# Eight-core four-layer network: barriers inside the local-attention block replaced by waits, and its work reordered across stages

## The diff under test

13 of the 14 inner barriers go; only the one behind the last feed-forward stays. In their place stand waits on the events of single steps, and the order on each engine is new:

- The scores of units 0 and 1 stand on TensorE around the last chunk's norm. Chunks 0 and 1 of batch 1 are projected, squared and multiplied between the last units of batch 0's attention, and chunks 0 and 1 of the next layer between the last steps of the feed-forward.
- Batch 0's output product runs inside batch 1's projections, in the two spare banks that the value tiles use; `turns_of` lists who has them in turn. The tiles' order is one chunk later.
- Batch 1's output products, the shift, and the layer norm of the feed-forward run in and behind the last units of batch 1's attention. The shift is cut into batch 0 (`shift_first`, after unit 2) and two halves of batch 1 (`shift_second`).
- The hidden values have two slots instead of one. The second part of the rotary products, the inverse norms, the hidden values and the Gelu results lie in other buffers. The down product of block n stands behind the wide product of block n + 1. The inverse deviation of block 3 stands between the Gelu groups of blocks 1 and 2.
- SyncE fetches by the events of single steps: the rest of layer 1's weights behind the moves of layer 1's second chunk, the next stage's weights after the last output product.

The diff, cut to its core (the small helpers `squared`, `value_set`, `deviation`, `inverse_deviation`, `gelus`, `products`, `attended`, `centred`, `normed`, `hidden_part` and `residual` hold the instructions that stood in the loops, with their waits):

```diff
+def turns_of(b):
+    v = [("v", t) for t in range(QT)]
+    return v if b == 0 else v[:2] + [("o", 0)] + v[2:4] + [("o", 1)] + v[4:]
...
 STAGES = ["load", "ln0", "a0_prep", "a0_post"]
-for _l in range(DEPTH):
-    for _b in range(BATCH):
-        STAGES += [f"f0_prep{_l}{_b}", f"f0_att{_l}{_b}", f"f0_out{_l}{_b}"]
-    STAGES += [f"f0_mlp{_l}"]
+STAGES += ["f0_mlp1"]
...
+                    if u < 2:
+                        pe.wait_ge(*FP[l, b]["product"](4 * (CHUNKS - 1 + u)))
+                        pe.wait_ge(*FP[l, b]["sq"](CHUNKS - 1 + u))
...
+                    if u == 0:
+                        pe.wait_ge(*FP[l, b]["log"](CHUNKS))
...
+            def project(l, b, i):
+                e = FP[l, b]
+                x, four, n = chunk(i)
+                s = slice(b * SEQ + n * BL, b * SEQ + (n + 1) * BL)
+                if i >= 2:
+                    pe.wait_ge(*e["product"](4 * (i - 1)))
+                    pe.wait_ge(*e["sq"](i - 1))
+                elif b:
+                    pe.wait_ge(*FA[l, 0]["probs"](8 * (QT - 1 + i)))
+                elif l:
+                    pe.wait_ge(*FM[l - 1]["hid"](11 + i))
+                for half in range(2):
+                    pe.matmul(bank[2 * (i % 2) + half], R[f"f0_qk{l}"][:, 2 * x + half, four * P:(four + 1) * P], hT[:, s],
+                              start=True, stop=True).then_inc(e["proj"].sem, 1)
+
+
+            def spare_bank(l, b, k):
+                if k >= 2:
+                    kind, n = turns_of(b)[k - 2]
+                    pe.wait_ge(*(FA[l, b]["vset"](n + 1) if kind == "v" else FO[l, 0]["y"](n + 1)))
+                elif b:
+                    pe.wait_ge(*FA[l, 0]["taken"](QT - 1 + k))
+                elif l:
+                    pe.wait_ge(*FM[l - 1]["y"](3 + k))
+                return bank[6 + k % 2]
+
+
+            def values(l, b, t):
+                dst = spare_bank(l, b, turns_of(b).index(("v", t)))
                 s = slice(b * SEQ + t * P, b * SEQ + (t + 1) * P)
-                pe.matmul(bank[6 + t % 2], hT[:, s], R[f"f0_wv{l}"], start=True, stop=True).then_inc(e["vmm"].sem, 1)
-
+                pe.matmul(dst, hT[:, s], R[f"f0_wv{l}"], start=True, stop=True).then_inc(FA[l, b]["vmm"].sem, 1)
+
+
+            def attended(l, b, n, dst):
+                pe.wait_ge(*FA[l, b]["taken"](4 * n + 4))
+                for g in range(4):
+                    mm = pe.matmul(dst, R[f"f0_wo{l}"][:, g, :], BF.o[:, g, blk(n)], start=(g == 0), stop=(g == 3))
+                mm.then_inc(FO[l, b]["o"].sem, 1)
...
+            def widened(l, n):
+                f = FM[l]
+                pe.wait_ge(*f["xh"](n + 1))
+                if n == 0:
+                    pe.wait_ge(*LNF[l]["log"](2))
+                    pe.wait_ge(*FO[l, 1]["y"](SB))
+                    pe.wait_ge(*FA[l, 1]["first"](QT))
+                    pe.wait_ge(*FA[l, 1]["second"](QT))
...
+            def narrowed(l, n):
+                f = FM[l]
+                pe.wait_ge(*(f["y"](n - 1) if n >= 2 else LNF[l]["log"](3 + n)))
...
-                        x, four, n = chunk(i)
-                        s = slice(b * SEQ + n * BL, b * SEQ + (n + 1) * BL)
+                    scores, turn, weigh = windowed(l, b)
+                    for i in range(1, CHUNKS):
...
+                            project(l, b, i)
+                        norms(FP[l, b], i - 1, FA[l, 0] if b else None)
+                        values(l, b, i - 1)
+                        if b and i in (2, 4):
+                            n = i // 2 - 1
+                            attended(l, 0, n, spare_bank(l, b, turns_of(b).index(("o", n))))
+                    values(l, b, CHUNKS - 1)
+                    scores(0)
+                    norms(FP[l, b], CHUNKS - 1)
+                    scores(1)
+                    for u in range(1, QT):
+                        if u + 1 < QT:
+                            scores(u + 1)
+                        turn(u - 1)
+                        if u >= 2:
+                            weigh(u - 2)
+                    if b == 0:
+                        weights_in(pe, f"f0{l}")
+                        pe.wait_ge(*FS[l]["h"](8 if l else 6))
+                        project(l, 1, 0)
+                        turn(QT - 1)
+                        weigh(QT - 2)
+                        project(l, 1, 1)
+                        weigh(QT - 1)
+                pe.wait_ge(*FA[l, 1]["probs"](8 * (QT - 1)))
+                mean(l, 0, 0)
+                attended(l, 1, 0, bank[1])
+                turn(QT - 1)
+                weigh(QT - 2)
+                pe.wait_ge(*FA[l, 1]["probs"](8 * QT))
+                mean(l, 1, 2)
+                variance(l, 0, 0)
+                weigh(QT - 1)
+                variance(l, 1, 3)
+                pe.wait_ge(*FA[l, 1]["taken"](QT - 1))
+                mean(l, 2, 6)
+                pe.wait_ge(*LNF[l]["cent"](2))
+                attended(l, 1, 1, bank[2])
+                variance(l, 2, 6)
+                widened(l, 0)
+                mean(l, 3, 7)
+                widened(l, 1)
+                variance(l, 3, 7)
+                narrowed(l, 0)
+                widened(l, 2)
+                narrowed(l, 1)
+                widened(l, 3)
+                narrowed(l, 2)
+                if l + 1 < DEPTH:
+                    weights_in(pe, f"f0{l + 1}_first")
+                    pe.wait_ge(*FS[l + 1]["h"](3))
+                    project(l + 1, 0, 0)
+                narrowed(l, 3)
+                if l + 1 < DEPTH:
+                    project(l + 1, 0, 1)
+            barrier(pe, "f0_mlp1")
...
+                    moved, take, soften = windowed(l, b)
+                    for i in range(1, CHUNKS):
...
+                            squared(l, b, i)
+                        inverse_norm(FP[l, b], i - 1)
+                        value_set(l, b, i - 1)
+                    value_set(l, b, CHUNKS - 1)
+                    inverse_norm(FP[l, b], CHUNKS - 1)
+                    for u in range(QT):
+                        if u >= 2:
+                            moved(u - 2)
+                        soften(u)
+                        if u >= 3:
+                            take(u - 3)
+                    moved(QT - 2)
+                    take(QT - 3)
+                    if b == 0:
+                        squared(l, 1, 0)
+                        moved(QT - 1)
+                        take(QT - 2)
+                        squared(l, 1, 1)
+                        take(QT - 1)
+                deviation(l, 0)
+                moved(QT - 1)
+                take(QT - 2)
+                inverse_deviation(l, 0)
+                deviation(l, 1)
+                take(QT - 1)
+                inverse_deviation(l, 1)
+                deviation(l, 2)
+                inverse_deviation(l, 2)
                 weights_in(act, f"f0{l}")
-                for n in range(BLOCKS):
-                    for c, m in enumerate(HROWS):
-                        k = 3 * n + c
-                        act.wait_ge(*f["g"](k + 1))
-                        if k >= 3:
-                            act.wait_ge(*f["hid"](k - 2))
-                        act.activation(gel[0:m, c, :], bank[c][0:m, :], ACT.Gelu, bias=R[f"f0_b1{l}"][0:m, 3 + c:4 + c]) \
-                           .then_inc(f["gelu"].sem, 1)
+                gelus(l, 0)
+                deviation(l, 3)
+                gelus(l, 1)
+                inverse_deviation(l, 3)
+                gelus(l, 2)
+                gelus(l, 3)
                 exp_and_log()
-                barrier(act, f"f0_mlp{l}")
+                if l + 1 < DEPTH:
+                    squared(l + 1, 0, 0)
+                    squared(l + 1, 0, 1)
+            barrier(act, "f0_mlp1")
...
+            def shift_second(e, n, written):
+                dve.wait_ge(*written)
+                t0, t1 = SEQ + n * BL, SEQ + (n + 1) * BL
+                if n == 0:
+                    dve.memset(hT[64:P, t0:t0 + 1], 0.0).then_inc(e["h"].sem, 1)
+                dve.tensor_copy(hT[0:64, t0:t1], xnT[0:64, t0:t1]).then_inc(e["h"].sem, 1)
+                first = 1 if n == 0 else 0
+                dve.tensor_copy(hT[64:P, t0 + first:t1], xnT[64:P, t0 + first - 1:t1 - 1]).then_inc(e["h"].sem, 1)
...
+                    moved, even_rows, highest = windowed(FA[l, b])
+                    for i in range(1, CHUNKS):
...
+                            products(l, b, i)
+                        scale_out(FP[l, b], i - 1)
+                        if b and i in (3, 5):
+                            n = i // 2 - 1
+                            attended(l, 0, n, bank[6 + turns_of(b).index(("o", n)) % 2])
+                    scale_out(FP[l, b], CHUNKS - 1)
+                    for u in range(QT):
+                        highest(u)
+                        if u >= 1:
+                            even_rows(u - 1)
+                        if u >= 2:
+                            moved(u - 2)
+                        if b and u == 2:
```

(44 more changed lines are left out.)

304 lines of the change are left out of this document (132 added, 172 removed).

## The computation

```python
DIM, DEPTH, HEADS, DIM_HEAD, WINDOW, INNER, HID = 128, 2, 8, 64, 64, 512, 341
def _layer(x, wqkv, qs, ksc, wo, lg, lb, w1, b1, w2, b2):
    h = shift_token(x)                  # upper 64 channels come from the token before
    q, k, v = split(h @ wqkv, 3)        # 8 heads of 64
    q, k = rotary_xpos(l2norm(q) * qs, l2norm(k) * ksc)
    o = local_attention(q, k, v)        # windows of 64 look at themselves and the one before
    x = x + o @ wo
    h = shift_token(x)
    h = (h - mean(h)) / sqrt(var(h) + 1e-05) * lg + lb
    a, g = split(h @ w1 + b1, 2)
    return x + (a * gelu(g)) @ w2 + b2
```

## The kernel as it stood

| what | us |
|---|---|
| median of 3 runs (range) | 1238.57 (1237.75 to 1265.54) |
| profiled execution | 1237.23 |
| its span on the slowest core (core 4) | 1235.5 |
| spans of the eight cores | 1225.1 to 1235.5 |
| busy on core 4: TensorE, VectorE, ScalarE, GpSimd | 955.2, 754.9, 577.4, 243.4 |
| the two layers of the local-attention block | 190.7 to 628.5 |

### Its profile

One profiled execution on the slowest core, in us unless ns is written; L12 is line 12 of the kernel. 1 busy time (PEld: TensorE's weight loads), 2 busy tenths in 40 slices (PEclk: granted clock), 3 DMA queues, 4 the chain that ended last, 5 costly groups with the idle time before them and its releaser, 6 DMA issues.

```text
span 1235.5 us, 23206 instructions; the slowest of 8 cores (1225.1 to 1235.5 us)
## 1 busy us (share of the span) xinstructions
PE 955.2 (77%) x9198; PEld 509.5 (41%) x9198; DVE 754.9 (61%) x1509; ACT 577.4 (47%) x1384; POOL 243.4 (20%) x258
## 2 busy tenths in 40 slices
PE   5669989689689978978965779987953375779986
PEld 2335543363453336345323432322443361652333
DVE  2843507768764776775545657766689944457731
ACT  3324554575654558556444026666410014335775
POOL 3020325407200450630040012233000013000010
PEclk9777999899899989979986769999865667887998
DMA  4873302504500260350401601000000013300000
GB/s 112 237 188 65 70 18 65 137 2 102 125 2 0 70 157 2 81 120 2 166 0 34 147 1 27 2 12 6 1 2 1 1 28 126 92 24 2 18 7 7
DMA packets 39740, 69.83 MB, mean 57 GB/s; under 512 B 11215, under 2 KB 14904, under 8 KB 38864
## 3 DMA queue, kind: packets, MB, share of 16 engines
q1 hardware_dynamic: 38608, 68.12, 22.0%
q10 hardware_dynamic: 1024, 0.23, 0.1%
HBM read 31.54 MB, written 11.72 MB: 35 GB/s over the span
## 4 chain that ended last, share of the span: by engine, by line
PE 54%; DVE 23%; ACT 9%; issue 5%; POOL 2%; DMA 2%; SPq 1%; ACTq 1%; PEld 0%; PEldq 0%; DVEq 0%
PE psum L963 5%; PE psum L926 4%; DVE arena L2004 4%; DVE m_part L1857 3%; DVE arena L1986 3%; PE psum L893 3%; PE psum L765 3%; PE psum L782 2%; PE psum L798 2%; PE psum L1100 2%; ACT arena L1502 2%; PE psum L1116 2%; PE psum L1118 2%; PE psum L1087 2%; PE psum L999 2%
## 5 line engine op out<-in xcount | busy, mean ns | idle before, releaser
L1502 ACT ACTIVATE arena<-psum 128x512 f32<-128x512 f32 (+1 forms) x352 | 185.7, 584 | 118.9 <-PE psum L926 68.3
L1857 DVE TENSOR_REDUCE m_part<-psum 128x2 f32<-128x1024 f32 (+1 forms) x128 | 147.1, 1184 | 48.9 <-PE psum L893 35.2
L2446 POOL TENSOR_TENSOR arena<-arena 128x512 f32<-128x512 f32 x64 | 107.8, 1699 | 235.4 <-DVE arena L2004 234.9
L926 PE MATMUL psum<-arena 128*128 128x256 bf16 (+2 forms) x448 | 96.2, 311 | 16.6 <-ACT arena L1502 6.0
L1421 ACT ACTIVATE arena<-psum,arena 128x128 f32<-128x128 f32 x256 | 92.9, 492 | 27.0 <-DVE arena L1810 27.0
L2004 DVE SCALAR_TENSOR_TENSOR arena<-psum,arena 128x512 f32<-128x512 f32 x128 | 87.0, 744 | 15.5 <-ACT arena L1586 12.7
L963 PE MATMUL psum<-arena 128*32 128x256 f32 (+3 forms) x896 | 76.1, 445 | 9.5 <-POOL arena L2421 4.6
L1421 ACT ACTIVATION_READ_ACCUMULATOR arena<-psum,arena 128x1 f32 x256 | 75.1, 333 | 0.0
L2421 POOL TENSOR_SCALAR_AFFINE_SELECT arena<-arena 128x128 f32<-128x128 f32 x128 | 36.5, 310 | 173.1 <-ACT arena L1502 173.0
L893 PE MATMUL psum<-arena 24*128 24x512 bf16 (+4 forms) x320 | 59.5, 388 | 13.1 <-DVE m_part L1857 5.5
L926 PEld LDWEIGHTS psum<-arena 128*128 128x128 bf16 x448 | 33.1, 99 | 86.4 <-ACT arena L1502 46.6
(11 more groups left out here) (287 smaller groups left out, 1859.6 us busy)
## 6 DMA issues: line engine op xcount, KB each, us to landing
arena<-arena SPq DMA_DIRECT2D x132, 128.0 KB, 2.4
arena<-parts SPq DMA_DIRECT2D x48, 192.0 KB, 7.1
arena<-arena SPq DMA_DIRECT2D x28, 256.0 KB, 3.4
arena<-in_f_w SPq DMA_DIRECT2D x2, 2048.0 KB
parts<-arena SPq DMA_DIRECT2D x5, 576.0 KB, 4.7
arena<-in_f_tab SPq DMA_DIRECT2D x1, 2048.0 KB
parts<-arena SPq DMA_DIRECT2D x10, 192.0 KB, 3.7
parts<-arena SPq DMA_DIRECT2D x5, 384.0 KB, 4.8
```

The costliest lines, as they stand in the source:

```text
L926: mm = pe.matmul(dst[:, at:at + q1 - q0], keys_of(r, True, slot, c, slice(kt * P, (kt + 1) * P)), B.Q[a.key_rows(r, True), slot, c, base + ...
L1502: act.activation(B.PT[:, n % 8, 0:cols], bank[a.logit_banks[n % len(a.logit_banks)]][:, 0:cols], ACT.Exp, scale=a.scale) \
L1857: dve.tensor_reduce(row[:, h0:h1 + 1:h1 - h0], score_ring[r % 2].rearrange("p (r x) -> p r x", r=2)[:, :, 0:x1 - x0], AX_X, ALU.max).then_ ...
L2446: pool.tensor_tensor(by_cos[:, i % 2, half], by_cos[:, i % 2, half], by_sin[:, i % 2, half], op).then_inc(e["sum"].sem, 1)
```

## A guess before measuring

No engine fills the edited part; barriers empty the pipeline where the leading engine changes. Layer 0's 18.7 us and layer 1's 14.0 give 32.7: 1237.2 - 32.7 = 1204.5, plus 1.3 for the median, 1206; range 1194 to 1221.

## On the chip

Change in run time: -2.5%.

The changed kernel takes **1208.06 us**, median of 4 runs (1206.48 to 1209.67), beside 1238.78 for the kernel before, run beside it: ratio 0.9753, 95% interval 0.974 to 0.9766, faster. The forecast was 1206, the range 1194 to 1221. The profiled execution takes 1208.23 us and its slowest core, 4 again, spans 1206.5: 29.0 less than before by either count. In some executions of every kernel a die, or both, shows a lower granted clock and the time is some per cent longer; the medians here count all executions, the ratios only the others.

A forecast was written before the change was run, and what follows sets the result against it.

The forecast's parts named there:

- Seam 1: Projections to attention, four times: scores no longer wait for the last scaling, so exponentials begin 3.1 us earlier.
- Seam 2: Batch 0's attention to batch 1's projections, batch 0's output product inside, twice: last scaling 2.6 us earlier.
- TensorE takes the bound from VectorE: Batch 1's projections: TensorE owes 30.1 us, until 304.8; VectorE could be there at 301; most of 11.9 is used up.
- The two waits: Batch 1's projections: values of tiles 3 and 5 wait for a bank until VectorE's addition, 1.4 and 1.3 us.
- The piece that costs: Batch 0's shift copies on VectorE after unit 2 of batch 1's attention: 1.0 us later, between 0 and 1.45.
- Seam 3: Batch 1's attention to the feed-forward, once a layer: last group 7.9 us earlier in layer 0, 6.2 in layer 1.
- The wait at variance 1: Between batch 1's attention and feed-forward: variance 1 waits 1.3 us, as ScalarE has other work in line.
- Seam 4: Layer 0's feed-forward to layer 1's projections, once: 3.0 us earlier, between 1.5 and 3.5.
- The clock: Rival: dense TensorE stretches, 164 us together, lower the clock; gain gone if 20% runs at half; chance 0.03.
- TensorE never waits: Rival: in batch 1's projections TensorE's queue gets ahead while VectorE scales, 2 x 2.7 us more, 1200.5; chance 0.15.
- Queues block each other: Rival: steps queue behind others, only what barriers cost alone comes back, 17 us, 1221.5; chance 0.17.
- The tables: Rival: in the feed-forward, three table loads of 1.28 us a layer aren't hidden, 7.7 us lost, 1214; chance 0.05.

The follow-up runs named there:

- experiments 1 to 3: Changed kernel with batch 0's output product, in turn, quartered (1210.9 us), doubled (1235.61 us), moved behind the scores of batch 1's unit 1 (1209.21 us).
- experiment 6: Changed kernel with batch 0's two shift copies moved from behind unit 2 to before unit 1 of batch 1's attention: 1207.98 us, ratio 0.971.
- experiment 5: Changed kernel run again, unedited, beside a later set of runs: 1220.21 us, ratio 0.9813 to the kernel before.
- 7: Changed kernel with layer 1's four half shift copies moved from before its projections into its batch 0 attention: 1215.44 us, ratio 0.9714.
- 9: Changed kernel, three moves: output product behind unit 1's scores, half shifts into layer 1's attention, batch 0's shift late in batch 1's attention: 1201.49 us.
- 11: Changed kernel with VectorE's copy of batch 0's unit 7 put ahead of the products of batch 1's chunk 0: 1224.0 us.

## Looking back

### Why the prediction was right, and where its steps were off

- **Seam 1** was right in its mechanism (first maximum straight behind the last scaling) and 0.2 short at the first exponential. The slow scores of unit 2 stayed, 1.99 us. What it didn't say is that TensorE would stand 5.46 us there and that attention would give part of the gain back.
- **Seam 2**: the step "TensorE takes the bound from VectorE" is shown by experiments 1 to 3. The two waits were over-sized: 1.4 and 1.3 us forecast, 0.51 each measured on core 2, which has its full clock there (on core 4, at 0.81 before the first, 0.24 and 0.51). From the weighing of unit 7 to the last projection core 2 takes 31.7 us, where 32.8 were forecast. So a core at full clock gains 3.7 here in both layers; core 4 lost 0.4 and 1.7 of it to the clock.
```profile
286.29 1.12 PE L1098 MATMUL psum<-arena,hT 128*128 128x512 f32 x2 [0.51 <-DVE xnT L2130]
...
298.23 1.12 PE L1098 MATMUL psum<-arena,hT 128*128 128x512 f32 x2 [0.51 <-DVE xnT L2130]
```
- **The piece that costs**: 1.0 forecast, 1.4 and 1.0 measured, and by experiment 6 moving the copies gives back 1.0 to 1.4 a layer.
- **Seam 3**: 0.6 and 2.0 too much. The wait at variance 1 was 0.88 us (1.3 forecast), and there was no hole in the wide products. Most of the rest of layer 1's miss is the clock: a core at full clock takes 41.3 us from the last weighing to the end, core 4 took 42.7. What takes the other 0.6 isn't separated.
- **Seam 4** is the term of mechanism that was mis-sized: 3.0 forecast, 1.4 measured. The step put the four half copies at about 1.5 us together; they took 3.07, and the two slow ones lie beside GpSimd's additions. The trace of before had a sign of it that I passed over: VectorE's scalings of one shape take 1.22 or 1.90 us while GpSimd is adding (core 4; its pairs of additions run from 206.02 to 209.52 and from 210.71 to 214.20).
```profile
207.18 1.22 DVE L1986 SCALAR_TENSOR_TENSOR arena<-arena 128x1024 f32<-128x1024 f32 x1
...
211.17 1.90 DVE L1986 SCALAR_TENSOR_TENSOR arena<-arena 128x1024 f32<-128x1024 f32 x1
```
So it is not every instruction beside GpSimd that is slow; what decides it isn't shown.
- **The clock**. The prediction says that the trace doesn't agree with the rule that dense matmuls on several cores lower it. That holds for the edited stretch of the trace of before only. The same trace has 0.81 on every core for 3 to 11 us between 34 and 47 us, ahead of the block. After, the dense stretches are granted 0.81 to 0.85 in the windows above, and core 4's edited stretch takes 407.2 us where 403.9 is the full-clock value: 3.3 of the 3.9 us by which the sum was too high. At full clock the change is worth 437.0 - 403.9 = 33.1 us, against 32.7 forecast: there seam 2 gives about 1 a layer more than forecast, and seams 3 and 4 together about 2.7 less. So the number is good partly because misses cancel.
- **Rivals**: "TensorE never waits" is nearly true of seam 2, but worth 1 us a layer and not 2.7. "Queues block each other" is true of one copy, 0.8 a layer. The tables cost nothing; the load takes 1.28 us and the next activation follows within 0.02, so of the 2.66 us that the prediction set beside it only the load shows. The clock takes 3.3 us of core 4 in the first pair and 15 on four cores in experiment 5, far from the 33 that it needed to turn the sign.

What stays open: why some cores lose clock in an execution and others of the same die don't, and whether the change brings the loss on. In the profiled executions of experiments 6, 7 and 9 no core has 0.81 in the edited stretch for more than 1.3 us, though the work is as dense. A version that joins experiments 3, 7 and 11 with the shift left at unit 2, the obvious next one, wasn't tried.

### What to carry to other kernels

When barriers go, look for the engine that leads next and count its whole queue through the seam: here 30 us of TensorE's work, with its waits, left a gain of 3 where 12 had been freed. Work that only fills must be put where the leader is idle, not where it leads; the same output product cost 6.5 us a layer inside the projections and nothing just behind them. And before a piece is moved into a wait, ask what the wait is for: if the piece feeds it, the wait moves along.
